# Layer 1 attention: each 128-column score and maxima product written as four 32-column products

**Profile.** One profiled execution on the slowest core, in us unless ns is written; L12 is line 12 of the kernel. 1 busy time (PEld: TensorE's weight loads), 2 busy tenths in 40 slices (PEclk: granted clock), 3 DMA queues, 4 the chain that ended last, 5 costly groups with the idle time before them and its releaser, 6 DMA issues. The chain is left out here.

```text
span 4894.8 us, 77182 instructions
## 1 busy us (share of the span) xinstructions
PE 4393.9 (90%) x21692; PEld 1698.4 (35%) x21692; DVE 3831.1 (78%) x4951; ACT 2972.4 (61%) x5561; POOL 487.8 (10%) x464
## 2 busy tenths in 40 slices
PE   7776669899999999999999999999999999499998
PEld 4443336222222232222233222223222222255555
DVE  6767866887878878787887877887878784599998
ACT  3444657377777757777765767775777777133333
POOL 1223324000000000000000000000000000033332
PEclk9887769799999999999999999999999999599999
DMA  3000015300000100000010000001000000000000
GB/s 105 0 1 0 0 41 189 97 20 15 19 16 18 34 14 15 20 15 20 14 38 15 14 21 15 21 14 31 21 14 21 14 14 1 18 14 15 13 14 15
DMA packets 95609, 121.88 MB, mean 25 GB/s; under 512 B 21628, under 2 KB 81794, under 8 KB 95237
## 3 DMA queue, kind: packets, MB, share of 16 engines
q1 hardware_dynamic: 95236, 117.23, 7.7%
HBM read 74.69 MB, written 41.94 MB: 24 GB/s over the span
## 5 line engine op out<-in xcount | busy, mean ns | idle before, releaser
L1241 DVE TENSOR_REDUCE a_halves<-ps 128x1 f32<-128x1024 f32 x2048 | 2430.2, 1220 | 571.6 <-PE ps L1355 571.5
L1330 ACT ACTIVATE a_prob<-ps 128x512 f32<-128x512 f32 x4096 | 2250.1, 598 | 963.1 <-PE ps L1387 907.8
L1387 PE MATMUL ps<-a_qs,a_ks 98*128 98x512 bf16 x4096 | 1426.3, 384 | 54.1 <-issue 39.6
L1355 PE MATMUL ps<-a_ks,a_qs 96*128 96x512 bf16 x4096 | 1247.5, 386 | 102.2 <-DVE a_halves L1241 85.3
L1398 PE MATMUL ps<-a_prob,a_vh 128*32 128x512 f32 x8192 | 1101.3, 610 | 2.7 <-ACT a_prob L1330 1.0
L1387 PEld LDWEIGHTS ps<-a_qs,a_ks 98*128 98x128 bf16 x4096 | 394.0, 97 | 1314.5 <-ACT a_prob L1330 899.8
L1355 PEld LDWEIGHTS ps<-a_ks,a_qs 96*128 96x128 bf16 x4096 | 388.5, 98 | 514.2 <-DVE a_halves L1241 171.4
L1719 PE MATMUL ps<-f_w_gu,f_xT 128*128 128x512 f32 (+1 forms) x768 | 333.3, 571 | 32.4 <-ACT f_xT L1564 32.4
L1301 POOL COPY a_vh<-a_v_all 128x256 f32 (+1 forms) x64 | 25.6, 401 | 3147.4 <-PE ps L1398 3024.8
L1398 PEld LDWEIGHTS ps<-a_prob,a_vh 128*32 128x32 f32 x8192 | 161.7, 108 | 428.7 <-ACT a_prob L1330 327.9
L1583 ACT ACTIVATE f_hT<-ps 128x512 f32<-128x512 f32 x64 | 38.2, 597 | 286.1 <-PE ps L1730 286.1
(11 more groups left out here) (204 smaller groups left out, 3665.0 us busy)
## 6 DMA issues: line engine op xcount, KB each, us to landing
qk_parts<-p_parts SPq DMA_DIRECT2D x64, 384.0 KB, 2.9
a_qs<-qk_parts SPq DMA_DIRECT2D x384, 64.0 KB, 2.1
a_ks<-qk_parts SPq DMA_DIRECT2D x384, 64.0 KB, 2.1
x<-in_L_attn_x SPq DMA_DIRECT2D x4, 2048.0 KB, 14.6
v_rows<-p_v SPq DMA_DIRECT2D x16, 512.0 KB, 3.8
a_v_all<-v_rows SPq DMA_DIRECT2D x4, 2048.0 KB, 8.5
out<-x SPq DMA_DIRECT2D x64, 128.0 KB, 1.7
m_w<-in_L_wmod SPq DMA_DIRECT2D x2, 1536.0 KB, 11.0
```

What stands on the lines that cost most here:

```text
L1241: step_read.done(dve.tensor_reduce(halves[:, r % 2, index // 2, index % 2:index % 2 + 1], slots[slot].rearrange("p a n -> p (a n)"), AX_X, ...
L1330: probs.done(act.activation(prob[:, t % 2, q, :], ps[:, bank(m)[0], :], ACT.Exp, scale=0.25))
L1355: ins = pe.matmul(slots[slot][:, q, :], qs[0:ROWS, r % RING, t * P:(t + 1) * P], ks[0:ROWS, r % RING, key:key + GN], start=True, stop=True)
L1387: scores.done(pe.matmul(ps[:, to, :], ks[0:ROWS + 2, r % RING, t * P:(t + 1) * P], qs[0:ROWS + 2, r % RING, q * GN:(q + 1) * GN], start=Tr ...
```

**Old kernel.**

| | us |
|---|---|
| time, median of 3 executions | 4,892.8 (4,884.5 to 4,894.0) |
| span of the profiled execution | 4,894.8 |
| TensorE matmuls busy | 4,393.9 (90%) |
| VectorE busy | 3,831.1 (78%) |
| ScalarE busy | 2,972.4 (61%) |
| maxima reductions, line 1241, 2,048 | 2,430.2, 1,220 ns each |
| exponentials, line 1330, 4,096 | 2,250.1, 598 ns each |
| scores, line 1387, 4,096 | 1,426.3, 384 ns each |
| maxima products, line 1355, 4,096 | 1,247.5, 386 ns each |
| weighing, line 1398, 8,192 records of 4,096 products | 1,101.3, 610 ns each |

**Computes.**

```python
x = L0_attn_x                                   # (4, 2048, 256)
...
h = _layernorm(x, axis=-1) * (1 + ca) + sa
x = x + ga * _L1_attn_ref(h, ...)
...
def _L1_attn_ref(x, Wq, Wk, Wv, Wp, bp):
    q, k, v = (split_heads(jnp.einsum('bgc,oc->bgo', x, W)) for W in (Wq, Wk, Wv))
    attn = jnp.einsum('bhqd,bhkd->bhqk', q, k) * hd ** (-0.5)
    attn = jax.nn.softmax(attn, axis=-1)
    o = jnp.einsum('bhqk,bhkd->bhqd', attn, v)
    o = o.transpose(0, 2, 1, 3).reshape(B, G, C)
    return jnp.einsum('bgc,oc->bgo', o, Wp) + bp
```

**Modification.** Each score product and each maxima product, so far one product with 128 stationary columns whose output covers all 128 partitions of a bank, becomes four products with 32 stationary columns each, which write the four partition quadrants of the same bank. All four read the same moving operand of 512 columns. The semaphore is raised by the last of the four (for a maxima step, by the last of eight).

```diff
 QB = 16
+QUAD = 32
...
                     for q in range(2):
                         key = (2 * half + q) * GN
-                        ins = pe.matmul(slots[slot][:, q, :], qs[0:ROWS, r % RING, t * P:(t + 1) * P],
-                                        ks[0:ROWS, r % RING, key:key + GN], start=True, stop=True)
+                        for j in range(GT):
+                            ins = pe.matmul(slots[slot][QUAD * j:QUAD * (j + 1), q, :],
+                                            qs[0:ROWS, r % RING, t * P + QUAD * j:t * P + QUAD * (j + 1)],
+                                            ks[0:ROWS, r % RING, key:key + GN], start=True, stop=True)
...
-                scores.done(pe.matmul(ps[:, to, :], ks[0:ROWS + 2, r % RING, t * P:(t + 1) * P],
-                                      qs[0:ROWS + 2, r % RING, q * GN:(q + 1) * GN], start=True, stop=True))
+                for j in range(GT):
+                    ins = pe.matmul(ps[QUAD * j:QUAD * (j + 1), to, :],
+                                    ks[0:ROWS + 2, r % RING, t * P + QUAD * j:t * P + QUAD * (j + 1)],
+                                    qs[0:ROWS + 2, r % RING, q * GN:(q + 1) * GN], start=True, stop=True)
+                scores.done(ins)
```

**Forecast.** TensorE was taken to set the pace in layer 1's attention. Closing both gaps allowed at most 235 us, ScalarE's loop 133; the prediction took 180, giving 4,710 us, range 4,635 to 5,170 us.

**Outcome.** Faster: a run takes 3.9% less time than it did.

The kernel with the change took 4,701.5 us (median, 4,696.3 to 4,706.1) beside 4,888.9 us for the kernel before: a ratio of 0.9611, 95% interval 0.9593 to 0.9629, about 187 us faster. Its profiled execution spans 4,694.5 us, 200.3 less than the one of before, and nearly all of that lies in the attention of layer 1: from the first maxima product to the last product of the stage it went from 3,308.1 to 3,111.5 us, 196.7 less.

A forecast was written before the change was run, and what follows sets the result against it.

The forecast's parts named there:

- the way into the weighing: Layer 1's attention: the weighing starts 0.31 us after the last 128-column product, 0.09 more than 0.22; the change should close this.
- the way out: Layer 1's attention: the next 128-column product starts 1.00 us behind the weighing, against about 0.86 for its streams, 0.14 more.
- both starts fall where the earlier work ends: At both gaps around the weighing, the next work starts at the earlier work's end, as a drain between column widths would do.
- Four quadrants: Condition for closing both gaps, at most 235 us: four 32-column products stream bf16 side by side as they do float32.
- The feed: Scores and maxima as four pairs: no row shows whether TensorE can be fed a load and a multiply each 0.055 us.
- The strongest way to a slower kernel: At an estimated 0.07 us a load-multiply pair, a product costs 0.28: +256 us, 5,150 us; slower overall 0.38.
- ScalarE's loop: Layer 1's attention: score, two exponentials at 0.56 and weighing allow about 2.71 us per tile, a gain of 133 us.
- its own rule: A changed tiling mode drains TensorE; with 32 columns everywhere both gaps at the weighing should close, at most 235 us.

**Why the prediction was right.**

**The main cause.** The kernel became 187 us faster (4,888.9 to 4,701.5 us) because scores, maxima products and the weighing now all have 32 stationary columns. Where neighbouring products differ in column width (the width of the pieces, 32, 64 or the whole 128, that lie side by side on the array), TensorE pauses for about 0.1 us, and the change took two such pauses out of each of 1,024 key tiles: the step from the last score to the weighing fell from 309 to 224 ns, the one from the weighing's second stream to the next score from 545 to 429. The pauses follow the width and not the narrowness: with the scores alone narrow the kernel took 5,068.8 us, with the maxima products alone narrow 5,282.0, and with 64 columns throughout 4,920.3, in each case with the long steps exactly where the widths of neighbours differ. Nor is it the type: from score to weighing it changes from bfloat16 to float32 in every one of these kernels, and the step is short where the widths agree.

The Trainium skill, "TensorEngine Tiling (Array Packing)", Key Properties, says that a change of tiling mode, not merely of tile, drains TensorE. The runs agree in that a pause stands at every change among the three widths, and add the price, 0.09 to 0.12 us a change; that the pause is a drain, no run shows by itself. In "When to Use Tiling" the same page of the Trainium skill names small dimensions as the reason for narrow columns; here the stationary operand has 128 columns, and splitting it paid by the neighbours' width alone.

The number of columns of a lone product does not count. The transpose of the maxima, one product of 16 columns, stood 218 ns behind a score of 128 columns and 112 ns ahead of the next, without a pause; beside scores in pieces of 32 it had one (204 ns on the way out). Whether that is because it is a transpose or because it stands alone, no run separates.

**The pauses were read rightly.** The prediction took 0.09 us on the way into the weighing and 0.14 on the way out from the timeline, 0.23 us in each of 1,024 tiles and 235 us in all. Measured were 0.085 and 0.116, so 0.20 a tile and, summed over the stage, 75.5 + 119.2 = 195 us. It also said that both starts fall where the earlier work ends; by its rows they fall 0.06 and 0.07 us before that end. The way out was sized a little high, since 0.86 us for the two streams was a round figure for 453 + 429 ns.

**Four quadrants do run side by side in bf16.** The prediction inferred this from the float32 weighing, where four records ran at a time. A score or maxima product in four pieces takes 215 to 219 ns from start to start, where one of 128 columns took 215 to 226.

**The feed was no limit.** The strongest way to a slower kernel was that TensorE could not be fed a load and a multiply every 0.055 us; at 0.07 us the kernel would have taken 5,150. The trace shows four such pairs in 215 ns, product after product, and 24,576 more pairs (46,268 loads instead of 21,692) fetched as 6.29 MB instead of 3.21 without more issue time before the scores (39.0 us against 39.6). Where the limit lies was not tried.

**What held the gain below its bound was only half foreseen.** The prediction held that ScalarE's loop (score, two exponentials, weighing) lets no tile go below 2.71 us, a gain of 133 us, and took 180 us as about the middle between that and 235. This bound was wrong: the median tile fell to 2.63 us. The prediction does not write the terms of 2.71 out; by its rows they come to about 0.86 + 0.43 + 2 x 0.56 + 0.30, the last from the end of the exponentials to the weighing. That 0.30 held the pause of TensorE itself. The second exponential of before ends at 2508.44 (2507.84 + 0.60), 0.16 us ahead of the weighing at 2508.60:

```profile
2507.84 0.60 ACT L1330 ACTIVATE a_prob<-ps 128x512 f32<-128x512 f32 x1
```

In the kernel after, the rows of the timeline are these, the second cut to the exponential that the weighing waits for and the third to the weighing's first half:

```profile
2644.55 2.23 ACT L1331 ACTIVATE a_prob<-ps 128x512 f32<-128x512 f32 x4 [0.40 <-PE ps L1391]
...
2645.20 0.60 ACT L1331 ACTIVATE a_prob<-ps 128x512 f32<-128x512 f32 x1
...
2645.85 0.64 PE L1404 MATMUL ps<-a_prob,a_vh 128*32 128x512 f32 x4
```

From the weighing to the score it is 0.88 us (2643.23 to 2644.11), to the exponential 0.44, to the end of the second exponential 1.25, and to the next weighing 0.05: 2.62 us, below the 2.71. ScalarE does end the wait now: 761 of the 1,024 weighings start about 53 ns behind their last exponential. It costs next to nothing, though: the step from score to weighing is 224 ns in these, and 220 where the exponential had ended over 0.2 us before.

The term that the prediction left out is the one it could have read from its own rule: the output transposes stayed 128 columns wide, and beside narrow scores they make new changes of width. Into an output transpose it is 329 ns instead of 218, out of it 203 instead of 108; with the transpose of the maxima these steps took 28 us more (some of it may be waits: the step into that transpose varies from 329 to 427 ns). So the account is 195 us from the weighing, 33 from the step from score to maxima product (27 of them in some 150 steps of over 250 ns, mostly waits for VectorE, and 3 to 4 ns in each of the others), less 28 for the transposes and about 3 in the rest: 197 us in the attention, by the two profiled executions. That the forecast of 4,710 us came within 9 us of the measured time is therefore partly luck: 180 us lay between a bound that was too low and a sum that was 40 us too high, and the 33 and the 28 us that it left out nearly cancelled.

**What stays open.** How the 0.1 us divides between emptying the array and loading the next stationary operand, no run separates in full. With the scores alone narrow, the load starts together with its multiply at a change of width (2602.25 and 2602.26 us, a wide maxima product behind a narrow score) and ahead of it without one (2603.89 and 2604.10, the weighing behind a narrow score). But a late load alone is not the pause. With everything 32 wide, the load of the weighing started with its multiply in 795 of 1,024 tiles, as in the kernel before, and the step was 224 ns and not 309; in the 158 tiles in which it started 0.15 to 0.4 us ahead the step was 220, and the two streams of the weighing lay 432 ns apart instead of 453.

**What to carry to other kernels.**

Count the changes of column width in TensorE's order of work, and price each at what the timeline shows as the excess over the usual spacing (here about 0.1 us); if narrow products must stand between wide ones, write the wide ones as narrow pieces too, all of them and at exactly the same width. Half of it was worse than none here: with the scores alone narrow a tile has four changes of width and the kernel took 5,069 us, with the maxima products alone narrow six and 5,282, against two and 4,889 before and none and 4,701 with all of them narrow. Then look for the operations that are left whole, such as transposes, because they pay now.

**What the runs showed of the hardware that was not expected.**

- A lone transpose with 16 or 64 stationary columns has no pause beside products of 128 columns (218 and 112 ns around the one of 16, 109 around those of 64); it is not the count of columns that makes the change.
- A change between 64 and 32 columns costs as much as one between 128 and 32: 313 ns against 309 into the weighing, 543 against 545 out of it.
- Four loads and four multiplies of 32 columns follow each other in 215 ns without a break, so feeding TensorE a load and a multiply took at most 54 ns.
- With 64 columns the step from score to maxima product is 240 ns, though the widths agree (226 with 128 columns, 219 with 32). No run explains these 14 to 21 ns.
